# Stores between loads, the first differences made ahead, and two roots moved to GpSimd

**Profile.** The page is one execution under the profiler, slowest core; times in us unless marked ns, Lnnn a source line. Parts: engine busy times, 40 slices in busy tenths (PEclk is TensorE's granted clock), DMA queues, the critical chain, the costliest instruction groups (busy, mean ns, idle before and its releaser), DMA issues.

```text
span 2547.9 us, 51307 instructions
## 1 busy us (share of the span) xinstructions
PE 2041.4 (80%) x15325; PEld 921.8 (36%) x15336; DVE 2352.7 (92%) x3881; ACT 2265.3 (89%) x2868; POOL 1581.9 (62%) x1450
## 2 busy tenths in 40 slices
PE   3787786777777777777777777768999989989778
PEld 3666665222222222222222222223444444444378
DVE  5999998899999999999999999988998989989767
ACT  2889997899999999999999999968888888888678
POOL 4566776999999999999999999901011100111155
PEclk8999999899999999999999999989999999999989
DMA  3011100544444444444444444489998989989541
GB/s 106 24 36 31 31 29 16 205 173 182 181 179 179 178 180 181 181 181 179 179 179 188 179 179 179 181 309 333 332 332 308 326 326 324 332 311 333 208 132 48
DMA packets 160648, 488.36 MB, mean 192 GB/s; under 512 B 19008, under 2 KB 44672, under 8 KB 160448
## 3 DMA queue, kind: packets, MB, share of 16 engines
q1 hardware_dynamic: 153296, 474.02, 50.0%
q0 software_dynamic: 4688, 12.83, 1.4%
q10 hardware_dynamic: 2592, 0.66, 0.1%
HBM read 252.32 MB, written 235.13 MB: 191 GB/s over the span
## 4 chain that ended last, share of the span: by engine, by line
ACT 36%; issue 22%; PE 17%; DVE 11%; DMA 10%; POOL 2%; ACTq 1%; DVEq 1%; SPq 0%
ACT YG L777 14%; ACT ARENA L766 13%; PE PSUM L1093 6%; PE PSUM L1036 5%; DMA STATS<-skew 4%; DVE ARENA L1244 4%; DMA skew<-HT 4%; ACT YG L766 3%; ACT ARENA L789 2%; DMA MN<-masks 2%; DVE SM L1401 1%; ACT YG L805 1%; ACT SM L828 1%; PE PSUM L1165 1%; PE PSUM L1174 1%
## 5 line engine op out<-in xcount | busy, mean ns | idle before, releaser
L614 POOL TENSOR_TENSOR ARENA<-HT 128x2048 f32<-128x2048 f32 x256 | 921.4, 3626 | 52.8 <-PE PSUM L1052 52.3
L1052 PE MATMUL PSUM<-ARENA,W1T 128*64 128x512 f32 x3072 | 724.9, 603 | 212.8 <-ACT YG L777 205.0
L766 ACT ACTIVATE ARENA<-ARENA 128x2048 f32<-128x2048 f32 x384 | 885.6, 2575 | 6.4 <-POOL ARENA L614 6.4
L1401 DVE BATCH_NORM_STATS2 SM<-PSUM 128x6 f32<-128x512 f32 x1024 | 645.5, 685 | 15.5 <-PE PSUM L1052 11.0
L777 ACT ACTIVATE YG<-PSUM 128x1024 f32<-128x1024 f32 x320 | 539.1, 1685 | 1.9 <-DMA kept<-YG 1.8
L1052 PEld LDWEIGHTS PSUM<-ARENA,W1T 128*64 128x64 f32 x3072 | 190.8, 136 | 741.0 <-issue 628.7
L1388 DVE TENSOR_TENSOR ARENA<-HT,PSUM 128x2048 f32<-128x2048 f32 x128 | 291.0, 2274 | 0.0
L1052 PE MATMUL PSUM<-YG,W1T 128*64 128x512 f32 x1024 | 245.6, 600 | 53.7 <-ACT YG L777 53.7
L636 POOL DMA_DIRECT2D skew<-HT x32 | 17.8, 557 | 425.6 <-ACT HT L837 425.6
L766 ACT ACTIVATE YG<-YG 128x2048 f32<-128x2048 f32 x128 | 281.0, 2583 | 0.0
L614 POOL TENSOR_TENSOR YG<-HT 128x2048 f32<-128x2048 f32 x64 | 231.7, 3620 | 0.0
(11 more groups left out here) (253 smaller groups left out, 4013.2 us busy)
## 6 DMA issues: line engine op xcount, KB each, us to landing
kept<-YG SPq DMA_DIRECT2D x416, 512.0 KB, 2.7
MN<-kept SPq DMA_DIRECT2D x224, 512.0 KB, 5.7
ARENA<-kept SPq DMA_DIRECT2D x192, 512.0 KB, 5.8
ARENA<-in_adj_dram SPq DMA_DIRECT2D x32, 256.0 KB, 2.7
STATS<-skew POOLq DMA_DIRECT2D x32, 256.0 KB, 6.1
resid<-YG SPq DMA_DIRECT2D x32, 128.0 KB, 1.7
masks<-MN SPq DMA_DIRECT2D x1, 4096.0 KB, 11.2
H<-masks SPq DMA_DIRECT2D x32, 128.0 KB, 4.7
```

What stands on the lines that cost most here:

```text
L614: pool.tensor_tensor(pairs(PD[k % RING]), ahead(b, k), here(b, k), ALU.subtract).then_inc(diff_pool, 1)
L766: act.activation(PD[k % RING], PD[k % RING], ACT.Abs).then_inc(abs_a, 1)
L1052: ins = pe.matmul(lane(phase, k)[half * MID:(half + 1) * MID, c * 512:(c + 1) * 512], W1T[:, :], split[:, 2 * c:2 * c + 2, half, :], start ...
L1401: ins = dve.bn_stats(BNS[:, k * 12 + i * 6:k * 12 + i * 6 + 6], lane(phase, k)[:, i * 512:(i + 1) * 512])
```

**Old kernel.**

| what | value |
|---|---|
| time, median of 3 runs | 2553.98 us (2550.31 to 2555.29) |
| profiled execution | 2549.67 us, span 2547.9 us |
| busy over the span | PE 2041.4 (80%), DVE 2352.7 (92%), ACT 2265.3 (89%), POOL 1581.9 (62%) |
| slices of the second pair sweep | PE 8 to 9 tenths, DMA 8 to 9 tenths |
| last PE matmul of the first pair sweep starts | 1667.92 us |
| last load of the last sweep issued, first store issued | 2458.09 us, 2458.94 us |

**Task.**

```python
def _L2_gnn_ref(x, A_init, W1, b1, g1, be1, W2, b2, Wg, bg, gg, beg, Wt, bt):
    D = jnp.abs(x[:, :, None, :] - x[:, None, :, :])
    h = jnp.einsum('bijc,oc->bijo', D, W1) + b1
    m = jnp.mean(h, axis=(0, 1, 2))
    v = jnp.mean((h - m) ** 2, axis=(0, 1, 2))
    h = (h - m) / jnp.sqrt(v + EPS) * g1 + be1
    h = _leaky(h)
    s = jnp.einsum('bijo,uo->biju', h, W2)[..., 0] + b2[0]
    s = jnp.where(A_init > 0, s, NEG)
    A = jax.nn.softmax(s, axis=-1)
    y = jnp.einsum('bij,bjc->bic', A, x)
    y = y @ Wg.T + bg
    mg = jnp.mean(y, axis=(0, 1))
    vg = jnp.mean((y - mg) ** 2, axis=(0, 1))
    y = (y - mg) / jnp.sqrt(vg + EPS) * gg + beg
    y = _leaky(y)
    return jnp.concatenate([x, y], axis=2) @ Wt.T + bt

def _L3_gnn_ref(input, adj):
    scores = jnp.matmul(input, jnp.swapaxes(input, 1, 2)) / math.sqrt(128)
    masked = jnp.where(adj > 0, scores, -1e12)
    return jnp.matmul(jax.nn.softmax(masked, axis=2), input)

h = jnp.maximum(_layernorm(x, axis=-1), 0.0)
x = x + _L2_gnn_ref(h, adj, ...)
h = jnp.maximum(_layernorm(x, axis=-1), 0.0)
x = x + _L3_gnn_ref(h, adj)
```

**Patch.** In the last sweep SyncE issues the loads of eight pairs of graphs first, then two stores and one pair's loads in turn. GpSimd makes the first two differences of the second pair sweep while the first sweep ends; ScalarE takes the magnitude of one before its last copy, and TensorE does the matmuls of that one before those of the statistics. Both roots become a power of -0.5 and one Newton step on GpSimd, in place of VectorE's addition, ScalarE's root and VectorE's reciprocal. The zeroing of four small tiles and a count by reductions move ahead of the first pair sweep. ScalarE sends the last graph's score out before the exponential of the graph before it.

```diff
--- before.py
+++ after.py
@@ -57,6 +57,7 @@
 FULL_AT, TR_AT, YG_AT = 12, 3, 8
 MASK_AT, NORM_AT, TRC_AT, BY_AT = 14, 2, 6, 12
 MASK_LOAD_AT = 12
+PAIRS_AHEAD = 8
 
 
 def wait(eng, sem, count):
@@ -504,16 +505,18 @@
                 wait(sp, mask_back, known(sp, pair * 16))
                 sp.dma_start(MN[:, bass.ds(cols, 2 * T * N)],
                              bass.AP(masks, cols, [[B * T * N, P], [1, 2 * T * N]])).then_inc(mask_back, 16)
-            rows_and_masks(0)
-            with sp.Fori(1, B // 2) as pair:
-                rows_and_masks(pair)
-
             def store(b, s):
                 start, ready = known(sp, b * (N * F)), known(sp, b + 1)
                 sp.wait_ge(fin3, ready)
                 sp.dma_start(bass.AP(out.tensor, start, [[F, P], [P * F, T], [1, F]]),
                              OUT[:, s, :].rearrange("p (t f) -> p t f", t=T)).then_inc(stored[s], 16)
-            with sp.Fori(0, B // 2) as pair:
+            for pair in range(PAIRS_AHEAD):
+                rows_and_masks(pair)
+            with sp.Fori(0, B // 2 - PAIRS_AHEAD) as pair:
+                store(pair * 2, 0)
+                store(pair * 2 + 1, 1)
+                rows_and_masks(pair + PAIRS_AHEAD)
+            with sp.Fori(B // 2 - PAIRS_AHEAD, B // 2) as pair:
                 store(pair * 2, 0)
                 store(pair * 2 + 1, 1)
             for s in range(2):
@@ -551,6 +554,16 @@
                 link(pool.tensor_tensor(RSTD[:, b * T:(b + 1) * T], RT[:, 1, :], RT[:, 2, :], ALU.mult))
                 link(pool.tensor_tensor(RT[:, 2, :], mean, RSTD[:, b * T:(b + 1) * T], ALU.mult))
                 pool.tensor_scalar(NBIAS[:, b * T:(b + 1) * T], RT[:, 2, :], -1.0, 0.0, ALU.mult, ALU.add).then_inc(ready, 1)
+
+            def inverse_root(out, var, n):
+
+                pool.wait_ge(sd_ready, n)
+                link(pool.tensor_tensor(RT[:, 0, 0:1], var, CONST[:, 0, 0:1], ALU.add))
+                link(pool.tensor_tensor(RT[:, 1, 0:1], RT[:, 0, 0:1], CONST[:, 1, 0:1], ALU.pow))
+                link(pool.tensor_tensor(RT[:, 2, 0:1], RT[:, 1, 0:1], RT[:, 1, 0:1], ALU.mult))
+                link(pool.tensor_tensor(RT[:, 2, 0:1], RT[:, 2, 0:1], RT[:, 0, 0:1], ALU.mult))
+                link(pool.tensor_scalar(RT[:, 2, 0:1], RT[:, 2, 0:1], -0.5, 1.5, ALU.mult, ALU.add))
+                pool.tensor_tensor(out, RT[:, 1, 0:1], RT[:, 2, 0:1], ALU.mult).then_inc(sd_root, 1)
 
             def input_norm(i):
 
@@ -621,6 +634,14 @@
                 pool.affine_select(out=fold, in_=fold, compare_op=ALU.not_equal, fill=1.0,
                                    base=off, pattern=[[-1, P]], channel_multiplier=1).then_inc(const_made, 1)
 
+            for q in range(MADE):
+                if MADE_AT[q] < DIFF_LEAD:
+
+                    pool.wait_ge(pair_a, 2 * ((B - 1) * STEPS + STEPS - RING + q + 1))
+                    pool.tensor_tensor(pairs(MD[q]), ahead(0, MADE_AT[q]), here(0, MADE_AT[q]), ALU.subtract).then_inc(diff_b, 1)
+
+            inverse_root(small[:, 12:13], small[:, 11:12], 1)
+
             def gathered(b):
 
                 wait(pool, yg_b, b)
@@ -640,6 +661,7 @@
                 wait(pool, own_b, b)
                 pool.dma_start(U[:, :, :], skew[:, :, :].rearrange("t p j -> p t j")).then_inc(u_in, 16)
             gathered(B - 1)
+            inverse_root(MV[:, 2:3], MV[:, 1:2], 2)
             for b in range(B):
                 row_norm(0, b, ag3, ln3)
 
@@ -776,17 +798,17 @@
                     wait_stored(act, b, m)
                     act.activation(OUTGOING[STORE_SLOT[m]], lane(phase, k), ACT.Copy).then_inc(copied_act, 1)
             triples(act, first_pass)
-            for k in range(STEPS - COPY_LAG, STEPS):
-                take_out(B - 1, (B - 1) % LANES, k)
-
-            act.wait_ge(sd_ready, 1)
-            act.activation(SCALE1, SCALE1, ACT.Sqrt).then_inc(sd_root, 1)
-            act.wait_ge(consts_b, 1)
 
             def magnitude(b, u, q):
 
                 act.wait_ge(diff_b, b * MADE + q + 1)
                 act.activation(MD[q], MD[q], ACT.Abs).then_inc(abs_b, 1)
+            for k in range(STEPS - COPY_LAG, STEPS):
+                if k == STEPS - 1:
+                    magnitude(0, 0, 0)
+                take_out(B - 1, (B - 1) % LANES, k)
+
+            act.wait_ge(consts_b, 1)
 
             def from_made(b, u, q):
 
@@ -835,18 +857,15 @@
                     act.wait_ge(score_b, (b + 1) * STEPS)
                     wait(act, skewed, b * 32 + 16 if not isinstance(b, int) or b > 0 else 0)
                     act.activation(SS[:, :], SCORE[parity], ACT.Identity, bias=C0).then_inc(s_out, 1)
-            for k in range(ABS_LEAD):
-                if k in MADE_AT:
-                    magnitude(0, 0, MADE_AT.index(k))
             for k in range(RECT_LEAD):
                 if k in RECT_ON_ACT:
                     from_kept(0, 0, k)
             couples(act, second_pass)
+            act_tail(B - 1, S_OUT_AT, 1)
             for b in (B - 1, B):
                 for k in range(STEPS):
-                    act_tail(b, k, 1)
-            act.wait_ge(sd_ready, 2)
-            act.activation(SCALEY, SCALEY, ACT.Sqrt).then_inc(sd_root, 1)
+                    if (b, k) != (B - 1, S_OUT_AT):
+                        act_tail(b, k, 1)
 
             act.wait_ge(bn_y, 1)
 
@@ -1055,18 +1074,22 @@
             triples(pe, first_pass)
 
 
+            def made_pair(b, u, q):
+
+                pe.wait_ge(abs_b, b * MADE + q + 1)
+                wait(pe, affine_made, b * MADE + q - 1)
+                pair_matmuls(MD[q], PW[(u + q) % 2]).then_inc(pair_b, 1)
+            last = max(k for k in range(STEPS) if (B - 1 + k) % LANES == 0)
+            wait_copied(pe, B - 1, last)
+            pe.wait_ge(stats_a, (B - 1) * STEPS + last + 1)
+            made_pair(0, 0, 0)
+
             pe.wait_ge(vstep, 1)
             pe.wait_ge(const_made, 9)
             pe.matmul(PS[0][:, 0:2], fold, small[:, 0:2], start=True, stop=True).then_inc(pstep, 1)
             pe.wait_ge(vstep, 2)
             pe.matmul(PS[0][:, 2:4], ones[0:MID, :], small[0:MID, 17:19], start=True, stop=True).then_inc(pstep, 1)
             pe.wait_ge(consts_b, 1)
-
-            def made_pair(b, u, q):
-
-                pe.wait_ge(abs_b, b * MADE + q + 1)
-                wait(pe, affine_made, b * MADE + q - 1)
-                pair_matmuls(MD[q], PW[(u + q) % 2]).then_inc(pair_b, 1)
 
             def score_matmuls(b, u, k):
 
@@ -1128,9 +1151,6 @@
                     for i, other in enumerate((U[:, 0, 0:P], U[:, 1, P:N], U[:, 0, P:N], U[:, 1, 0:P])):
                         ins = pe.transpose(PS[0][:, i * P:(i + 1) * P], other, ident[:, :])
                     ins.then_inc(full_b, 1)
-            for k in range(PAIR_LEAD):
-                if k in MADE_AT:
-                    made_pair(0, 0, MADE_AT.index(k))
             couples(pe, second_pass)
             for b in (B - 1, B):
                 for k in range(STEPS):
@@ -1372,6 +1392,15 @@
             for i in range(2):
                 dve.wait_ge(x_saved[i], 16 * (B // 2))
             dve.wait_ge(ht3, B)
+            dve.memset(W2P[:, :], 0.0)
+            dve.memset(WLIN[:, :], 0.0)
+            dve.memset(WREL[:, :], 0.0)
+            chain(dve.memset(U[:, :, :], 0.0))
+            by_step = ident[:, :].rearrange("p (a k) -> p a k", k=SPAN)
+            for i, k in enumerate(MADE_AT + LEAKY_KEPT):
+                chain(dve.tensor_reduce(small[:, 32 + i:33 + i], by_step[:, :, k], AX_X, ALU.add))
+            chain(dve.tensor_reduce(small[:, 28:29], small[:, 32:32 + MADE + len(LEAKY_KEPT)], AX_X, ALU.add))
+            chain(dve.tensor_scalar(small[:, 28:29], small[:, 28:29], -1.0, 1.0, ALU.mult, ALU.add))
 
             def first_pass(b, phase):
                 for k in range(STEPS):
@@ -1435,10 +1464,8 @@
 
             chain(dve.tensor_scalar(sm[:, 8:10], PS[0][:, 0:2], 0.5 / B, None, ALU.mult))
             chain(dve.tensor_tensor(sm[:, 10:11], sm[:, 8:9], sm[:, 8:9], ALU.mult))
-            chain(dve.tensor_tensor(sm[:, 11:12], sm[:, 9:10], sm[:, 10:11], ALU.subtract))
-            dve.tensor_scalar(SCALE1, sm[:, 11:12], EPS, None, ALU.add).then_inc(sd_ready, 1)
+            dve.tensor_tensor(sm[:, 11:12], sm[:, 9:10], sm[:, 10:11], ALU.subtract).then_inc(sd_ready, 1)
             dve.wait_ge(sd_root, 1)
-            chain(dve.reciprocal(sm[:, 12:13], SCALE1))
             chain(dve.tensor_tensor(SCALE1, sm[:, 12:13], G1, ALU.mult))
 
             chain(dve.tensor_tensor(sm[:, 13:14], sm[:, 8:9], B1, ALU.add))
@@ -1461,10 +1488,6 @@
             chain(dve.tensor_scalar(sm[:, 26:27], sm[:, 22:23], 1 - LEAK, None, ALU.mult))
             chain(dve.scalar_tensor_tensor(sm[:, 26:27], sm[:, 26:27], -1.0, sm[:, 26:27], ALU.mult, ALU.max))
             chain(dve.tensor_tensor(sm[:, 26:27], sm[:, 26:27], W2C, ALU.mult))
-            dve.memset(W2P[:, :], 0.0)
-            dve.memset(WLIN[:, :], 0.0)
-            dve.memset(WREL[:, :], 0.0)
```

(14 more changed lines are left out.)

**After the run.** The edit saved 1.1% of the run time.

The kernel after took 2525.26 us in the median of 4 runs (2521.12 to 2526.63), against 2553.49 us before (2550.31 to 2555.29): 28.2 us less, ratio 0.9888, 95% interval 0.9871 to 0.9905. The two profiled executions lie 23.7 us apart (2549.67 and 2525.97 us), so the traces hold most of the gain.

A forecast was written before the change was run, and what follows sets the result against it. The prediction saw time lost at two seams, where engines work one after another, and inside the last sweep. Savings of 7 + 0.6 + 5.4 = 13 us from 2553.49 us gave 2541 us, range 2535 to 2548.

The forecast's parts named there:

- a second pair sweep that starts sooner: Middle seam: pair matmuls ahead of the constants let scores start nearly 8 us sooner; counted as 7 us because loads start no earlier.
- the last seam: Between second pair sweep and last sweep: last score sent before the exponential, mask 2.3 us sooner, 1.7 us taken back, net 0.6 us.
- the output stores: Last sweep: VectorE waits 5.44 us for the first output store; stores between the loads remove all of it, 5.4 us.
- the root's move to GpSimd: At both seams: GpSimd's six steps cost some 1.7 us more than ScalarE's root with its reciprocal.
- The way to a slower kernel: Second sweep's loads stay the limit, early scores buy nothing, SyncE issues last sweep's loads late: about 2560 us; chance slower 0.03.

**Why the prediction was wrong.**

The direction was right, and so, in the main, were the three parts that the prediction priced: it counted 7 us for a second pair sweep that starts sooner, 0.6 us for the last seam (between the second pair sweep and the last sweep) and 5.4 us for the output stores, 13 us in all, and the traces show 5.9, 0.2 and 6.5 us, 12.6 us. That these come so close to 13 us is in part luck: one fell short and another ran over, each for a reason that was not counted. What failed is that the sum has no term for the second pair sweep itself. The prediction took it to run as before, only shifted, and priced the root's move to GpSimd by the chain at the seams alone. The sweep became 11.1 us shorter (676.0 to 664.9 us from the first to the 31st score sent out).

**The main cause of the excess: 14 table loads in the loop of the second pair sweep.** Before the change ScalarE took the first root by its square-root function just ahead of that loop, and the loop's softmax uses the exponential. ScalarE's groups of the kernel before have a load of 1283 ns, 14 times, on a line of the loop's body: one in each of its 14 turns, though only the first could have needed it. With the roots on GpSimd no other table is wanted and the loads are gone. One unused exponential behind the root of the kernel before, which puts one load into idle time and takes 14 out of the loop, took the time from 2553.33 to 2541.41 us, 11.9 us less, with everything else as before. One unused square root ahead of the loop of the kernel after brought the 14 loads back and took it from 2525.26 to 2537.3 us, 12.0 us more.

**What a load of 1.28 us costs there.** ScalarE's timeline of the kernel before, in the loop:

```profile
1730.91 1.28 ACT L796 ACT_TABLE_LOAD   x1 [2.92 <-PE PSUM L1036]
1732.21 1.20 ACT L796 ACTIVATE ARENA<-PSUM,PC 128x1024 f32<-128x1024 f32 x1
```

ScalarE has just waited 2.92 us for TensorE, and the load begins only when the pair matmuls have arrived, in front of the affine step rather than of the exponential, so the idle time ahead of it does not hide it. Behind it stand the exponentials and the next magnitude, for which TensorE waits. TensorE's waits in the second pair sweep, before and then after (us in total, times, longest):

```profile
PE PSUM L1036 <- ACT ARENA L789: 45.6, 30, 1.9
PE PSUM L1129 <- DMA STATS<-skew: 12.2, 15, 2.4
PE PSUM L1093 <- DVE ARENA L1502: 4.8, 14, 0.3
```

```profile
PE PSUM L1055 <- ACT ARENA L805: 35.5, 30, 1.2
PE PSUM L1152 <- DMA STATS<-skew: 23.6, 29, 2.3
```

The wait for ScalarE's magnitude (first line of each) falls from 45.6 to 35.5 us. The wait for the skewed scores from the DMA engines (second line) grows from 12.2 to 23.6 us, with a DMA share of 0.94 instead of 0.91. So these two about cancel; what remains is 7.5 us of TensorE's busy time (613.0 to 605.5 us for the same matmuls) and 4.8 us of waiting for VectorE, 14 times, in the kernel before, which the waits after no longer list. The busy time goes with the clock. In one turn before, around a wait of 1.92 us for the magnitude (columns: stretch, length, busy time (instructions) of PE, PEld, DVE, ACT and POOL, granted TensorE clock with 1.00 for 2.4 GHz and 0.50 for 1.2 GHz, DMA share, GB/s):

```profile
1905.40:1912.80 7.40, 7.09 (x92) 3.27 (x92) 6.04 (x9) 5.44 (x6) 0.00 (x0) 1.00 0.97 345
1912.80:1915.40 2.60, 0.64 (x9) 0.16 (x9) 2.44 (x6) 2.60 (x6) 0.00 (x0) 1.00 0.93 282
1915.40:1920.30 4.90, 4.90 (x28) 1.98 (x32) 3.02 (x3) 3.75 (x5) 1.44 (x3) 0.65 0.64 257
```

TensorE ran at 1.00, stood mostly idle for 2.6 us, and then got 0.65 in the mean of the next 4.9 us, part of them at the lower of its two levels. The wait of 1.9 us behind a load stands in all 14 turns; the clock fell in some of them only. The whole turn, behind the one before it, in which the clock did not fall:

```profile
1860.60:1905.40 44.80, 40.57 (x505) 19.02 (x505) 40.85 (x49) 37.76 (x40) 4.60 (x8) 1.00 0.94 328
1905.40:1951.40 46.00, 42.13 (x505) 19.48 (x505) 40.42 (x48) 37.28 (x40) 4.50 (x8) 0.96 0.89 318
```

In this trace of the kernel before, the clock fell in four of the 14 turns; these took 46.0 to 46.6 us (46.2 in the mean), the other ten 44.1 to 45.3 us (44.7). With the unused exponential ahead of the loop it fell in none, and the 14 turns took 44.1 us in the mean. So, by these means, a load cost about 0.6 us in a turn in which the clock held, and about 2.0 us in one in which it fell. With the unused square root in the kernel after, the clock fell in nine of the 14 turns (45.7 to 47.9 us). That the kernels with the loads scatter more from run to run for the same reason is likely, but not shown: each has one trace. The clock also fell once without a load, in the first turn of the kernel after (0.96), behind a wait of 2.3 us for skewed scores.

The Trainium skill's page "ScalarE: Activation LUTs", section "What ACT_TABLE_LOAD costs", gives 1283 ns for a load, and the traces have the same mean of 1283 ns; it adds a drain of some 1380 ns, which is not seen behind the load in ScalarE's two rows above, where the affine step begins 0.02 us after the load's end. Its section "Table sets: the hidden batching unit" puts the exponential and the square root into different sets, and the 14 loads with the root on ScalarE against none without it agree.

**The same step, a second time.** The second root left one such load at the head of the last sweep, ahead of its first exponential. ScalarE's first instruction of that sweep, the load, and VectorE's first output, before:

```profile
2425.79 2.19 ACT L858 ACTIVATE ARENA<-XR,PC 128x256 f32<-128x256 f32 x4 [0.81 <-DVE PC L1570]
2438.03 1.28 ACT L875 ACT_TABLE_LOAD   x1
2449.86 0.60 DVE L1587 SCALAR_TENSOR_TENSOR ARENA<-PSUM,rs,XR 128x128 f32<-128x128 f32 x2
```

After:

```profile
2408.64 2.18 ACT L877 ACTIVATE ARENA<-XR,PC 128x256 f32<-128x256 f32 x4 [4.41 <-DVE PC L1584]
2431.33 0.60 DVE L1601 SCALAR_TENSOR_TENSOR ARENA<-PSUM,rs,XR 128x128 f32<-128x128 f32 x2
```

From the first of these to the output it is 24.07 us before and 22.69 us after, 1.4 us less. It is not the place of the stores: with all loads ahead of the stores again, and no root on ScalarE, it is 22.68 us, and in the kernel before with the unused exponential, which keeps this load, 24.06 us. This is why the last sweep gained 6.5 us and not only the 5.4 us of the wait for the store.

**Where it could have been read.** The page of the kernel before does not show these loads: its groups end with 253 smaller ones left out, and 18.0 us was among them. ScalarE's own groups in the sweep's window list the row. The prediction rests on rows of the two seams and the last sweep; at either root a load stands in idle time, and where the way back to the exponential's table was paid was not asked.

**The parts that held.** The prediction had VectorE wait 5.4 us for the first output store, a delay that is never made up. In the kernel after, with all loads of the last sweep issued ahead of its stores again, the time was 2532.96 us, 7.7 us more, and VectorE waited 6.14 us at the third output. From ScalarE's first instruction of the last sweep to the end it took 121.4 us, against 115.6 us with the stores in between: next to nothing was made up. With the first graph's differences, magnitude and pair matmuls put back behind the constants, the kernel after took 2531.39 us, 6.1 us more. The prediction had nearly 8 us for these earlier scores and took 1 us off because the loads start no sooner. The first score matmuls did come 7.6 us sooner, and 5.9 us were left when the first graph's scores were sent out. Nearly all of this loss is the clock and not the loads: at a granted clock of 0.54 the first seven groups of eight score matmuls, to the next pair matmuls, took 5.80 us, up to 1.11 us a group; before, with the slow stretch spent in part on the pair matmuls, the same seven took 4.21 us. GpSimd's root costs 1.4 us more than ScalarE's from the variance to the scale (2.20 instead of 0.82 us), where 1.7 us were counted. In the last seam it takes back nearly all of the 1.5 us by which the mask comes sooner there, where 2.3 us were counted.

**The rivals.** The way to a slower kernel, late loads in the last sweep and early scores that buy nothing, did not come about: after the change VectorE's waits in the last sweep list none for the loaded rows, and the early scores are worth the 6.1 us above.

**What to carry to other kernels.**

When an activation function moves off ScalarE, or onto it, look for the table loads in every loop that follows, not at its own line: here one root of a single column outside a loop cost 12 us inside it. If such a function has to stay, a one-column use of the loop's own function ahead of the loop, in idle time, gives that part of the gain without moving the root (11.9 us here). And a queue that issues a sweep's stores only after all of its loads delays the first output, which two output buffers did not bridge here.

**What the runs showed of the hardware that was not expected.**

A table load that stands inside a loop ran in every turn, whatever table was active: 14 loads of 1283 ns in 14 turns, although nothing in the loop uses another table than the exponential's, as the run with one exponential ahead of the loop and no load inside it shows. A delay of 1.28 us on ScalarE cost TensorE now less and now more than its own length: about 0.6 us in the ten turns in which the granted clock stayed at 1.00, and about 2.0 us in the four in which it fell, to 0.65 over 4.9 us in the turn shown above.
